# Edge loop: where GpSimd copies a pair's gather indices and passes on the landings

## The edit

`gather` now works on indices that are already in `stg`. Between its third and fourth gather GpSimd waits for the landing of the other slot's pair, passes it on, and copies the next pair's indices to the other slot of `stg`. The first three copies stand before the loop. `gidx` gets two more padded entries, since the copy looks one pair further ahead.

```diff
--- before.py
+++ after.py
@@ -26,7 +26,7 @@
 PAIR = 2 * P
 NPAIR = E // PAIR + NB
 NCH = 2 * NPAIR
-NASK = NPAIR + 2
+NASK = NPAIR + 4
 HEADS, C = 4, 32
 CAP = 10
 LN_EPS = 1e-5
@@ -294,40 +294,54 @@
             eng.wait_ge(S("hn_Tp"), 1)
             g.memset(hn[:], 0.0).then_inc(S("zeros_ready"), 1)
             eng.wait_ge(S("tabs"), 1)
-            rounds = eng.value_load(tabs[0:1, 2 * NB:2 * NB + 1], min_val=2, max_val=NASK // 2)
+            rounds = eng.value_load(tabs[0:1, 2 * NB:2 * NB + 1], min_val=2, max_val=NPAIR // 2 + 1)
             eng.wait_ge(S("tables_stored"), 32)
             eng.wait_ge(S("indices_ready"), 2)
 
-            def gather(i, s, first=False):
-
-                if not first:
-                    eng.wait_ge(S("msg_ready"), 2 * i - 1 + s)
-                g.tensor_copy(stg[:, s, :], gidx[:, bass.ds(2 * i + s, 1), :].rearrange("p o k -> p (o k)"))\
+            def rows(s, t, k):
+
+                g.indirect_dma_start(
+                    out=G[:, s, t, k, :], out_offset=None, in_=(Ptab, Qtab)[t],
+                    in_offset=bass.IndirectOffsetOnAxis(ap=stg[:, s, 2 * t + k:2 * t + k + 1], axis=0),
+                ).then_inc(S(f"slot{s}_landed"), 16)
+
+            def indices(pair, s):
+
+                g.tensor_copy(stg[:, s, :], gidx[:, bass.ds(pair, 1), :].rearrange("p o k -> p (o k)"))\
                  .then_inc(S("stg_ready"), 1)
+
+            def gather(i, s):
+
+                eng.wait_ge(S("msg_ready"), 2 * i - 1 + s)
                 eng.wait_ge(S("stg_ready"), 2 * i + s + 1)
                 g.sem_inc(S("pairs_asked"), 1)
-                for t, tab in ((0, Ptab), (1, Qtab)):
-                    for k in range(2):
-                        g.indirect_dma_start(
-                            out=G[:, s, t, k, :], out_offset=None, in_=tab,
-                            in_offset=bass.IndirectOffsetOnAxis(ap=stg[:, s, 2 * t + k:2 * t + k + 1], axis=0),
-                        ).then_inc(S(f"slot{s}_landed"), 16)
-
-            gather(0, 0, first=True)
+                rows(s, 0, 0)
+                rows(s, 0, 1)
+                rows(s, 1, 0)
+                eng.wait_ge(S(f"slot{1 - s}_landed"), 64 * i + 64 * s)
+                g.sem_inc(S("gathered"), 1)
+                indices(2 * i + s + 1, 1 - s)
+                rows(s, 1, 1)
+
+            indices(0, 0)
+            indices(1, 1)
+            eng.wait_ge(S("stg_ready"), 2)
+            for t in range(2):
+                for k in range(2):
+                    rows(0, t, k)
             g.sem_inc(S("gathered"), 1)
             eng.wait_ge(S("spans_masked"), 1)
             g.partition_all_reduce(rngm[:].rearrange("p a c -> p (a c)"), rngp[:].rearrange("p a c -> p (a c)"),
                                    P, bass.bass_isa.ReduceOp.max).then_inc(S("spans_reduced"), 1)
-            gather(0, 1, first=True)
+            for t in range(2):
+                for k in range(2):
+                    rows(1, t, k)
             eng.wait_ge(S("slot0_landed"), 64)
             g.sem_inc(S("gathered"), 1)
+            indices(2, 0)
             with eng.Fori(1, rounds) as i:
                 gather(i, 0)
-                eng.wait_ge(S("slot1_landed"), 64 * i)
-                g.sem_inc(S("gathered"), 1)
                 gather(i, 1)
-                eng.wait_ge(S("slot0_landed"), 64 * i + 64)
-                g.sem_inc(S("gathered"), 1)
             eng.wait_ge(S("slot1_landed"), 64 * rounds)
             g.sem_inc(S("gathered"), 1)
             eng.wait_ge(S("slot0_landed"), 64 * rounds)
```

## The computation

```python
row, col = (edge_index[0], edge_index[1])
m = jnp.concatenate([x[row], x[col]], axis=1)
m = jax.nn.relu(m @ Wm1 + bm1)
m = jax.nn.relu(m @ Wm2 + bm2)
m_sum = jax.ops.segment_sum(m, row, num_segments=x.shape[0])
```

## Where the time went without the edit

| | |
|---|---|
| median of 3 runs | 1045.11 us (1044.65 to 1050.82) |
| the profiled execution | 1043.49 us, span 1041.7 us |
| busy in the span: TensorE, VectorE, ScalarE, GpSimd | 837.2, 681.5, 512.8, 498.0 us |
| chain that ended last: TensorE, GpSimd, issue, VectorE | 37%, 24%, 16%, 14% |
| gathers (line 311): from `Ptab`, from `Qtab` | 140 and 140, mean 965 and 1046 ns |
| index copies (line 305) | 70, median 204 ns |
| 146 to 254 us: TensorE, VectorE, ScalarE, GpSimd busy | 83.35, 60.96, 56.12, 75.94 us of 108 |

### Profiler output for the unedited kernel

The page is one execution under the profiler, slowest core; times in us unless marked ns, Lnnn a source line. Parts: engine busy times, 40 slices in busy tenths (PEclk is TensorE's granted clock), DMA queues, the critical chain, the costliest instruction groups (busy, mean ns, idle before and its releaser), DMA issues.

```text
span 1041.7 us, 17387 instructions
## 1 busy us (share of the span) xinstructions
PE 837.2 (80%) x4955; PEld 540.7 (52%) x4965; DVE 681.5 (65%) x1846; ACT 512.8 (49%) x972; POOL 498.0 (48%) x443
## 2 busy tenths in 40 slices
PE   3999918887978787978787888799779978999447
PEld 2578617776767676867676445222333224232433
DVE  7399945565545565555555617997589857996551
ACT  2220014555645565555555412888369853897100
POOL 0000046767666767676765000698039920896000
PEclk9999969999998999999999998899889987899668
DMA  3110012322232322232223100000000000000000
GB/s 71 55 50 1 1 50 90 88 86 90 81 85 76 91 85 90 86 90 77 88 87 71 41 0 1 1 0 1 1 0 1 1 1 0 1 0 1 1 1 20
DMA packets 23696, 43.19 MB, mean 41 GB/s; under 512 B 7025, under 2 KB 14194, under 8 KB 23666
## 3 DMA queue, kind: packets, MB, share of 16 engines
q0 software_dynamic: 13440, 36.72, 12.1%
q1 hardware_dynamic: 10226, 6.11, 2.1%
HBM read 40.18 MB, written 2.62 MB: 41 GB/s over the span
## 4 chain that ended last, share of the span: by engine, by line
PE 37%; POOL 24%; issue 16%; DVE 14%; ACT 4%; DVEq 2%; POOLq 1%; DMA 1%; ACTq 0%
POOL G L311 17%; PE PS L1187 9%; PE PS L951 7%; PE PS L1122 4%; POOL G L344 4%; DVE edge L713 3%; PE PS L1084 3%; POOL edge L344 2%; PE PS L1233 1%; PE PS L1148 1%; POOL stg L305 1%; PE PS L1216 1%; PE PS L1171 1%; PE PS L1170 1%; DVE n1T L759 1%
## 5 line engine op out<-in xcount | busy, mean ns | idle before, releaser
L311 POOL DMA_INDIRECT G<-Ptab,stg x140 | 135.1, 965 | 80.4 <-POOL stg L305 55.3
L311 POOL DMA_INDIRECT G<-Qtab,stg x140 | 146.5, 1046 | 42.7 <-issue 28.6
L397 ACT ACTIVATE hots<-hots,sew 128x128 bf16<-128x128 bf16 x408 | 126.6, 388 | 76.6 <-PE PS L1004 70.8
L344 POOL TENSOR_TENSOR G<-cntf,CT 128x1024 f32<-128x1024 f32 x30 | 72.2, 2405 | 177.1 <-ACT cntf L496 173.2
L1187 PE MATMUL PS<-G,HX 128*33 128x512 f32 x264 | 127.6, 617 | 24.5 <-POOL G L344 20.3
L713 DVE TENSOR_TENSOR edge<-G 128x512 f32 x68 | 47.1, 692 | 114.2 <-POOLq L327 56.3
L750 DVE TENSOR_SCALAR OHd<-early,dstf 128x1024 bf16<-128x1024 f16 x136 | 69.0, 547 | 32.9 <-PE PS L1004 32.9
L409 ACT ACTIVATE late<-PS 128x512 f32<-128x512 f32 x68 | 40.6, 597 | 90.5 <-PE PS L999 90.5
L1187 PEld LDWEIGHTS PS<-G,HX 128*33 128x33 f32 x264 | 26.4, 113 | 110.3 <-issue 56.7
L998 PE MATMUL PS<-Wm,edge 128*128 128x256 f32 x272 | 82.0, 384 | 0.0
L999 PE MATMUL PS<-Wm,edge 128*128 128x256 f32 x272 | 81.4, 381 | 0.0
(11 more groups left out here) (303 smaller groups left out, 1808.7 us busy)
## 6 DMA issues: line engine op xcount, KB each, us to landing
G<-Ptab,stg POOLq DMA_INDIRECT x140
G<-Qtab,stg POOLq DMA_INDIRECT x140
Ptab<-BT SPq DMA_DIRECT2D x1, 1024.0 KB, 4.7
Qtab<-BT SPq DMA_DIRECT2D x1, 1024.0 KB, 7.1
G<-in_L_gnn_Wn SPq DMA_DIRECT2D x1, 1024.0 KB, 5.1
x<-in_x SPq DMA_DIRECT2D x1, 512.0 KB, 4.2
Wm<-in_L_gnn_Wm SPq DMA_DIRECT2D x2, 256.0 KB
out_x<-x SPq DMA_DIRECT2D x1, 512.0 KB, 3.2
```

The costliest lines, as they stand in the source:

```text
L311: g.indirect_dma_start(out=G[:, s, t, k, :], out_offset=None, in_=tab, in_offset=bass.IndirectOffsetOnAxis(ap=stg[:, s, 2 * t + k:2 * t + ...
L344: g.tensor_tensor(EC[n % RINGS], Eb[pooled(n) % RINGS], CT[:, n % NB, :], ALU.mult)\
L397: a.activation(OHe[:, k, j, :], OHs[:, k, :], ACT.Copy, scale=sew[:, j, bass.ds(2 * g + k, 1)])
```

## A guess before measuring

It took GpSimd to be in the edge loop's chain on nearly every pair; 68 x 0.49 = 33 us saved, about 29 kept, led to 1016 us, with 1008 to 1034 us in 8 of 10 cases.

## Measured

The edit saved 3.3% of the run time.

The changed kernel takes 1011.62 us (median of 4 runs, 1010.3 to 1014.04), the kernel before 1044.88 us beside it: a ratio of 0.9672, 95% interval 0.9632 to 0.9712, 33 us less.

The account below looks back on a forecast made before the run.

Parts of the forecast that it names:

- 0.79 becomes 0.30, 0.49 us less: Edge loop, behind each index copy: GpSimd's idle time shrinks to an ordinary gap, taking a pair from 5.90 to 5.41 us.
- the 0.30 us that the prediction borrowed from the gaps between gathers: Ordinary gap of 0.30 us, estimated for the fourth gather behind the copy and for the next pair's first.
- should not hold: New landing wait before the fourth gather: claimed not to hold GpSimd, the landing being passed on by 2.56 us before the add.
- the slow case that the prediction gave (1065 us): Landing wait outlasts the third gather, draining GpSimd 0.8 us every pair: 20 us more, 1065 us; chance of ending slower 0.05.
- TensorE and VectorE can follow: Edge loop: both can keep the faster rhythm, as two adds behind a block's end came 4.11 us apart.
- of 33 us about 29 stay: Whole edge loop: 68 x 0.49 = 33 us gained, about 29 kept after longer waits at block ends.
- The 4 us kept back for block ends: At 8 block ends GpSimd already waits 0.90 us for the add and will wait longer, so 33 us became about 29.

## Looking back

### Why the prediction was right

The prediction was 1016 us, range 1008 to 1034; measured were 1011.62 us, against 1044.88 us before. The main cause is the one that it named: GpSimd sets the edge loop's rhythm, and the 0.79 us in which it stood behind each index copy, waiting for that copy's own semaphore, is no longer there. A steady pair went from 5.90 to 5.35 us, and the whole edge loop, from its first add to its last, from 409.5 to 373.6 us. Alone, with the landing still passed on late, the early copy took the kernel to 1028.66 us; with VectorE's add also moved by five tiny memsets to 1017.13 us, 28 of the 33 us. The earlier passing on of the landing, alone, made the kernel slower, 1054.43 us, a ratio of 1.0079 to the kernel before; in its trace the edge loop was 7.9 us longer than before, and the attention layers 7.6 us, at a granted clock of TensorE of 0.89 instead of 0.91.

The forecast lies close, but in part because misses offset each other: the gain of a pair was larger than in its sum, and the attention layers gave some of it back.

Point by point:

- The idle time behind each copy, "0.79 becomes 0.30, 0.49 us less" a pair: measured 0.55 us in a steady pair, and 0.60 us as the median of all distances of two adds (5.90 to 5.30 us). The gap in front of a pair's first gather is 0.30 us as said. Behind the copy it is 0.16 us and not the 0.30 us that the prediction borrowed from the gaps between gathers; the last gather became 0.12 us shorter, and the copy 0.19 us longer, since it now falls into VectorE's one-hot matrices (342.00 to 342.88 us; another copy of the changed kernel, at 326.26 us and ahead of such matrices, took 0.19 us).
- The wait for the other slot's landing, now ahead of the fourth gather, "should not hold" GpSimd: right. With wait and copy one gather earlier the kernel took 1015.94 us and the wait still cost next to nothing; two gathers earlier it cost 0.8 us a pair, 1059.45 us. The copy that waited for the landing started 2.07 us behind the last gather's end there, and the third gather ends about 3.8 us behind it. So the slow case that the prediction gave (1065 us) is real, but sets in two gathers further ahead than where the change waits. The Trainium skill, "DMA: Bandwidth & Descriptors", "Anatomy of one DMA — SWDGE (gpsimd) path", puts the fixed cost of a DMA issued by GpSimd, from setup to completion, at about 2.0 us. The trace's 2.07 us is close to it, though it is counted from the end of the gather's own 0.95 us on GpSimd and has the moving of the data in it.
- "TensorE and VectorE can follow", and of 33 us about 29 stay: they follow, since VectorE still waits 1.70 us for GpSimd in a steady pair. The 4 us kept back for block ends were about right: with 0.60 us for each of 67 distances the full sum is 40 us, and the loop shrank by 35.9 us. Across a block's end nothing was won (adds 9.20 us apart before, 9.23 us after), and behind it the next two distances fell from 4.11 and 5.41 to 4.39 and 4.30 us. So what the sum had too small was the gain of a pair. Another 2.3 us came ahead of the loop, and 4.6 us were lost in the attention layers, where TensorE was busy 301.69 instead of 296.92 us for the same 952 matmuls, at a granted clock of 0.90 instead of 0.91. The prediction had no term for either.
- What it did not see: it took the place where the landing is passed on as free, if only the wait does not hold, and gave it no term. It is not free. The place sets when VectorE's add starts, and a gather that starts while the add is running is stretched. With the earlier passing on alone the add started at 232.02 us, the second gather at 232.09 us, and it took 1.43 us; with the early copy and a late passing on the third gather took 1.40 us. Five memsets in front of the add took both back to 0.95 us and the kernels from 1054.43 to 1038.66 us and from 1028.66 to 1017.13 us. In the change the add starts at 340.52 us, in the middle of a gather (339.94 to 340.89 us), and ends before the third has gone far: neither is stretched. That is why the two halves, 1028.66 and 1054.43 us, do not add up to the change's 1011.62 us. With the add moved they do: in the edge loop alone the early copy brought 409.5 - 382.6 = 26.9 us and the earlier passing on 409.5 - 401.0 = 8.5 us, together 35.4 of the change's 35.9 us. With the passing on early and the add moved, a pair's fourth gather took 0.95 us instead of 1.15, as it started behind VectorE's one-hot matrices and no longer beside them. That the steady pairs of the change escape the collision with the add is luck of the prediction: nothing in it asked which gather the add would meet.

### What to carry to other kernels

An engine that issues the transfers and sets the rhythm should not wait for its own small preparation: make it one step ahead, in another buffer, and the semaphore's wait (0.79 us here, four times the copy itself) is gone. Put the wait for a landing where enough issued work lies behind it; here two gathers were enough and one was not. When an ordering of two engines' work gives less than its idle times promise, look at the durations: an instruction that grew from 0.95 to 1.4 us tells of a collision, and moving the other engine's instruction by 0.3 us shows whether it is that. When two kernels differ by a few us, compare the changed stage by itself: here a stage that no edit touched took 342.8 to 350.9 us.

### What the hardware showed that was not expected

A gather on GpSimd is sensitive at its start, to an operation of VectorE with two SBUF inputs. Started 0.07 us behind the start of the add it took 1.43 us, started 0.10 us in front of it 0.95 us, and the add kept its 0.69 us in both. The same shows at a block's end in the changed kernel: `n1T<-CT,cntf`, also of two SBUF inputs, starts at 345.18 us and ends at 346.40 us; the gather that starts at 345.47 us takes 1.75 us. Both stretched gathers end 0.81 or 0.82 us behind the end of VectorE's operation. That holds throughout the eight traces: 255 gathers started 0.046 us or more behind the start of an add or of `n1T<-CT,cntf`, with over 0.13 us of it left, and all of them ended 0.81 to 0.85 us behind its end; the 35 that started up to 0.04 us behind an add's start took 0.94 to 0.97 us. So, past that first 0.04 us, the stretch is the longer, the earlier in the operation the gather starts. VectorE's one-hot matrices, which read one tensor and a column of scalars, did it too, by less: the last gather of a pair in the kernel before took 1.15 us beside them, and 0.95 us behind them in the kernel with the early passing on and the moved add alone.

The Trainium skill, "SBUF — State Buffer", "SBUF: two separate sides", states that VectorE and GpSimd share one pair of ports as an exclusive lock, taken by a VectorE operation with two SBUF inputs against a GpSimd operation that reads SBUF, that the one that starts first has it for its whole instruction, and that the other blocks. The stretched gathers agree, as they read their indices from SBUF. In one point the trace differs: an add that starts within a running gather is not held (340.52 us, 0.69 us), so the gather does not keep the lock over its whole 0.95 us. That the ports are the reason is the page's account; the runs show the times.

Work added can make a kernel faster: five useless memsets per pair, 0.17 us of VectorE, gave 16 us in one kernel and 12 us in the other.
